# Maximum pass: the diagonal blocks of the source product cleared by VectorE instead of GpSimd

### What is the reference?

```python
node_adj_norm = node_adj.at[idx, idx].add(-dn)     # both adjacencies are adj, diagonal removed
edge_adj_norm = edge_adj.at[idx, idx].add(-de)
node_support = node_adj_norm @ h                   # the "source product" of the maximum pass
for each of 3 heads:
    hW = h @ W
    att = where(edge_adj > 0, e_plus[None, :], NEG_INF)
    att = where(edge_adj < 0, e_minus[None, :], att)
    att = softmax(att, axis=1)
    edge_support += att * edge_adj @ hW
```

### What was edited?

The clear leaves GpSimd's program and goes to VectorE's, to the head of step n, before that step's waits and maxima. It waits for the same transfer and raises the same semaphore. TensorE gets one wait more before the heads pass, on a count that GpSimd raises at the kernel's start.

```diff
@@ GpSimd, maximum pass
                 for g in range(G):
                     n = G * q + g
-                    if g == q:
-                        pool.wait_ge(loaded[4 + q % 4], 16 * (landed[PASS_MAX] + 2 * q + q // 4 + 1))
-                        d = diagonal_blocks(4 + q % 4)
-                        pool.tensor_tensor(d, d, not_i[:].unsqueeze(1).broadcast_to([P, B, P]), ALU.mult)\
-                            .then_inc(S["diagonal_ready"], 1)
                     if g % 2:
@@ TensorE, before the heads pass
             pe.wait_ge(S["hw_copied"], T)
 
+            pe.wait_ge(S["probs_free"], 4)
             for k in range(HEADS * STEPS):
@@ VectorE
+            def clear_group(n):
+                q = n // G
+                if n % G == q:
+                    dve.wait_ge(loaded[4 + q % 4], 16 * (landed[PASS_MAX] + 2 * q + q // 4 + 1))
+                    d = diagonal_blocks(4 + q % 4)
+                    v.tensor_tensor(d, d, not_i[:].unsqueeze(1).broadcast_to([P, B, P]), ALU.mult)\
+                        .then_inc(S["diagonal_ready"], 1)
+
@@ VectorE, maxima
                     tile = ring[n % 4]
+                    clear_group(n)
                     no_edge, not_positive_edge = even_masks[n // 2 % 2], odd_masks[n // 2 % 2]
```

### Where does the old version spend its time?

How to read it: one execution, slowest core, us unless ns; L and a number is a source line. 1 busy time by engine, 2 the same in 40 slices (tenths; PEclk the granted TensorE clock), 3 DMA queues, 4 the chain that set the end, 5 groups by cost and what they waited for, 6 DMA issues and landing times.

```text
span 2574.3 us, 18910 instructions
## 1 busy us (share of the span) xinstructions
PE 2204.8 (86%) x6172; PEld 970.3 (38%) x6172; DVE 1904.8 (74%) x2520; ACT 1484.5 (58%) x1577; POOL 177.6 (7%) x263
## 2 busy tenths in 40 slices
PE   6776656565499999999999869993799999999999
PEld 4232222222244444444444434441233334444444
DVE  8998999999998888888986755889999992000000
ACT  3016999999977777777775723331788873001000
POOL 2001111121110000000000010111000000000000
PEclk8587877777799999999999979996899999999999
DMA  9999999899663333334313049994666668998995
GB/s 358 386 386 399 345 344 343 319 338 391 237 246 120 116 127 122 119 117 127 123 42 131 1 138 355 357 361 144 230 228 214 214 210 294 302 301 295 309 312 178
DMA packets 182560, 622.80 MB, mean 242 GB/s; under 512 B 13696, under 2 KB 28512, under 8 KB 139712
## 3 DMA queue, kind: packets, MB, share of 16 engines
q1 hardware_dynamic: 163520, 552.94, 62.1%
q0 software_dynamic: 18944, 68.68, 7.3%
HBM read 592.00 MB, written 29.56 MB: 241 GB/s over the span
## 4 chain that ended last, share of the span: by engine, by line
PE 63%; DVE 14%; ACT 5%; issue 4%; POOL 0%; DMA 0%; DVEq 0%; ACTq 0%
PE bank L719 25%; PE bank L911 17%; PE bank L815 9%; PE bank L865 8%; DVE arena L1701 7%; PE bank L870 2%; ACT arena L1072 2%; DVE arena L1912 1%; DVE arena L1602 1%; DVE arena L2043 1%; ACT arena L1061 1%; DVE arena L1985 1%; DVE arena L1398 0%; ACT arena L1175 0%; PE bank L738 0%
## 5 line engine op out<-in xcount | busy, mean ns | idle before, releaser
L719 PE MATMUL bank<-arena 128*128 128x512 f32 x1536 | 661.5, 593 | 12.0 <-DVE arena L1770 12.0
L911 PE MATMUL bank<-arena 128*128 128x512 f32 x1024 | 442.0, 592 | 0.3 <-ACT arena L1273 0.3
L1701 DVE CUSTOM_DVE_ANT_0 arena<-arena 128x2048 f32<-128x2048 uint8 x192 | 434.8, 2317 | 7.8 <-issue 5.9
L1770 DVE TENSOR_TENSOR arena<-arena 128x2048 f32<-128x2048 f32 x192 | 433.7, 2286 | 4.5 <-ACT arena L1104 2.6
L719 PEld LDWEIGHTS bank<-arena 128*128 128x128 f32 x1536 | 292.2, 190 | 380.7 <-issue 380.2
L699 PE MATMUL bank<-arena 128*128 128x512 f32 x512 | 264.2, 671 | 165.7 <-POOL arena L473 138.4
L1072 ACT ACTIVATE arena<-arena 128x2048 f32<-128x2048 f32 x192 | 382.3, 1996 | 14.0 <-DVE arena L1701 12.7
L1104 ACT ACTIVATE arena<-arena 128x2048 f32<-128x2048 f32 x127 | 242.7, 1912 | 139.0 <-DVE arena L1759 139.0
L2063 DVE TENSOR_TENSOR arena<-arena,bank 128x512 f32<-128x512 f32 x8 | 5.3, 686 | 415.7 <-PE bank L885 415.7
L911 PEld LDWEIGHTS bank<-arena 128*128 128x128 f32 x1024 | 193.4, 190 | 238.3 <-issue 237.7
L865 PE MATMUL bank<-arena 128*128 128x512 f32 x512 | 238.7, 609 | 10.7 <-DVE arena L2043 10.6
(11 more groups left out here) (275 smaller groups left out, 2147.9 us busy)
## 6 DMA issues: line engine op xcount, KB each, us to landing
arena<-in_adjT SPq DMA_DIRECT2D x384, 1024.0 KB, 7.2
arena<-in_adj SPq DMA_DIRECT2D x128, 1024.0 KB, 5.3
mask_d<-arena POOLq DMA_DIRECT2D x64, 256.0 KB, 6.3
arena<-mask_d POOLq DMA_DIRECT2D x32, 512.0 KB, 8.0
arena<-hw_d SPq DMA_DIRECT2D x64, 192.0 KB, 2.3
hw_d<-hw_c POOLq DMA_DIRECT2D x32, 192.0 KB, 4.3
arena<-nm_d POOLq DMA_DIRECT2D x6, 1024.0 KB, 10.0
arena<-gat_d POOLq DMA_DIRECT2D x4, 1024.0 KB, 5.7
```

What stands on the lines that cost most here:

```text
L719: last = pe.matmul(banks[B * half + b][:], hw_ring[n % HRING][:, h * C:(h + 1) * C], probs[k % 4][:, b * CH:(b + 1) * CH], start=(t == 0 a ...
L911: last = pe.matmul(banks[spec_banks[half][b]][:], stationary[:, t, :], ring[slot][:, b * CH:(b + 1) * CH], start=(t == 0), stop=(t == T - 1))
L1701: v.tensor_tensor_reduce(logits[k % 3], mask, e_row, FAR_UNIT, FAR, ALU.add, ALU.min, NMF[:, col:col + 1])\
L1770: v.tensor_tensor(probs[k % 4], probs[k % 4], ring[k // HEADS % HRING], ALU.mult)\
```

### What were the times without the change?

| quantity | value |
|---|---|
| time, median of 3 runs | 2573.88 us (2573.55 to 2575.95) |
| the profiled execution | 2576.09 us, span in the profile 2574.3 us |
| maximum pass | about 212 to 696 us of the span |
| PE busy over the span | 2204.8 us, 86% |
| DVE busy over the span | 1904.8 us, 74% |
| ACT busy over the span | 1484.5 us, 58% |
| POOL busy over the span | 177.6 us, 7% |

### Did it help?

New time over old: 1.0038, so close to no change.

| | before | after |
|---|---|---|
| time, median | 2575.35 us (2573.55 to 2576.09) | 2584.82 us (2583.41 to 2586.55) |
| ratio to before | | 1.0038, 95% interval 1.0028 to 1.0048 |
| span of the profiled execution | 2574.3 us | 2582.6 us |
| steady part of the heads pass begins (40 matmuls without a gap) | 710.85 us | 718.38 us |
| the 192 maxima of the pass, mean of one | 2317 ns | 2282 ns |

Both medians are over six runs, those of before among them the three shown above. The change costs 9.5 us. The two traces put 7.5 us of the spans' 8.3 us ahead of the heads pass, so the loss is made in the maximum pass.

The account below looks back on a forecast made before the run. VectorE was taken to set the maximum pass's pace, just ahead of ScalarE (60.00 and 59.55 of 60 us busy). The sum 2573.9 - 2.5 + 2 gave about 2573 us, with 0 to 1 us allowed for other groups; range 2568 to 2579.

Parts of the forecast that it names:

- my sum: Whole forecast: 2573.9 us, less 2.5 for the exchange of clears, plus 2 at the pass's end, about 2573 us.
- What goes: Maximum pass: eight GpSimd clears, 1.38 us each, stop holding VectorE; 6.5 us saved, 9 us at most.
- What comes: Maximum pass: eight clears added to VectorE at 693 ns each, 5.5 us; net on VectorE -1 to -3.5 us.
- How late the clear comes: Last tile: VectorE reaches its head just before GpSimd's store at 682.23; TensorE's group starts near 682.9 instead of 678.98.
- About 2 us at the end of the pass: Last group ends at 689.3, projection near 690; ScalarE's weight copy, at 687.73 before, waits for it: about +2 us.
- The other groups "mostly absorbed": Same lateness at the other seven groups, mostly absorbed by TensorE's idle time and three logits buffers: 0 to 1 us.
- My way to the other side: ScalarE stopped 2 to 3 us at four odd-numbered diagonal groups, without slack: about 2581 us; slower by over 0.2%, chance 0.20.

### Why was the prediction wrong?

The prediction was 2573 us, no measurable change; the kernel took 2584.82 us against 2575.35 us, 9.5 us slower. The main cause is the place of the clear in time. TensorE gets the diagonal group late, the projection of the head weights stands behind that group in its program, ScalarE's copy waits for the projection (17.5 us in seven waits, 2.1 us before), and VectorE, which sets the pace, waits for ScalarE's buffers (9.3 us in front of its maxima, 1.9 us before). The runs show it: the changed kernel with its clears one step earlier took 2571.14 us, 13.7 us less, and with its clears as late as ever but the projection issued ahead of the group it took 2571.28 us. In my sum's terms, the exchange of clears brought 4.3 us, the end of the pass cost 4.0 us and the six groups before it 9.7 us, where I had 2.5, 2 and 0 to 1 us.

**What goes: GpSimd's hold on VectorE, 6.5 to 9 us. Right.** In the trace before, each of the eight clears made one VectorE operation longer, six maxima and two mask operations, by 8.5 us together. The kernel with neither clears nor waits took 2568.19 us against 2575.44 us before, so GpSimd's clears had cost 7.2 us in all.

**What comes: eight clears on VectorE, 5.5 us, for a net gain of 1 to 3.5 us, 2.5 in the sum. Right for the busy time, too small for the gain.** They lasted 0.68 us each, so VectorE's busy time fell by 8.5 - 5.5 = 3.0 us. With the clears one step early the exchange brought 4.3 us (2571.14 against 2575.44 us). Of the 5.5 us only 3.0 reached the end (2571.14 against 2568.19 us without clears). A likely reason is that ScalarE, nearly as full, set part of the pace; no run shows this alone. I also passed over a wait in the trace before: at one step GpSimd's clear was itself late, and ScalarE waited 2.12 us for the projection. With early clears this wait is gone. It may be what makes the gain larger than 3.0 us; no run shows it. It is the same chain as the one that cost the time after.

**How late the clear comes: wrong, the first failed step.** I took the head of the last step from GpSimd's mask store at 682.23 us and put the group's start at 682.9, 3.9 us later than it had been. But that store was released by an increment that stands alone in VectorE's program, and this increment ran ahead of the work in front of it. The first maximum of that step began at 685.34 us in the trace before. In the trace after, the same store starts at 686.31 us, and the clear that precedes the increment in the program starts at 688.49 us (start us, us, engine, line):

```profile
686.28 2.28 DVE L1706 CUSTOM_DVE_ANT_0 arena<-arena 128x2048 f32<-128x2048 uint8 x1
686.31 0.54 POOL L472 DMA_DIRECT2D mask_d<-arena  x1 [5.23 <-DVEq L1680]
...
688.49 0.68 DVE L1594 TENSOR_TENSOR arena<-arena,not_i 128x512 f32<-128x512 f32 x1
...
689.32 5.50 PE L694 MATMUL bank<-arena 128*128 128x512 f32 x8 [20.72 <-DVE arena L1594]
...
694.66 0.81 PE L681 MATMUL bank<-arena,hT_t 128*128 128x384 f32 x2
...
695.50 0.49 ACT L1038 ACTIVATE hw_c<-bank 128x384 f32<-128x384 f32 x1 [3.59 <-PE bank L681]
```

Measured against the step's first maximum, TensorE's last group began 6.4 us ahead before (678.98 against 685.34) and 0.2 us behind after (689.32 against 689.10): 6.6 us later, not 3.9.

**About 2 us at the end of the pass: the right mechanism, too small.** With only the last clear put one step early the kernel took 2580.84 us, so the end costs 4.0 us against 2584.82 us. The chain of waits after runs as I had drawn it (start us, us, what):

```profile
688.56 0.62 DVE arena L1594
...
689.32 5.50 PE bank L694 x8
694.82 0.66 PE bank L681 x2
...
695.50 0.50 ACT hw_c L1038
...
696.28 2.14 DMA hw_d<-hw_c
```

**The other groups "mostly absorbed", 0 to 1 us: wrong, and the largest error.** They cost 9.7 us (2580.84 us with only the last clear early, 2571.14 us with all of them early). I counted on TensorE's idle time and on three logits buffers. Idle time ahead of a late group can't help what is behind it, and the buffers cover ScalarE only while it has time to win a delay back. It had next to none: 59.55 of 60 us busy, a figure that I quoted and didn't apply. ScalarE's seven waits after lasted 3.25, 0.72, 3.91, 1.72, 3.93, 0.36 and 3.59 us. The four long ones are the odd-numbered groups, where a single group stands between the clear and the projection; at the even-numbered ones two groups stand between them, but the copy comes a step later. My way to the other side said just this, four stops of 2 to 3 us and 2581 us; it was the case that happened, to which I had given a chance of 0.20, and its stops were a little too short.

**Whether it is the lateness or VectorE's added work.** Lateness: without a clear on any engine, but with TensorE starting the groups as late, the kernel took 2579.23 us against 2568.19 us. And with the clears left on GpSimd, but held back until VectorE had finished the step before, it took 2601.31 us; there GpSimd's stores and loads came later too.

What stays open: how the 9.7 us divide over the six steps, since only the last was moved alone.

### What carries over to other kernels?

When work moves to another engine, ask first when its result will now be ready, and only then what it costs; here the two costs were priced about right, and the time by which the result came later decided. Then walk down the consumer's program and list everything that stands behind the late instruction. Here TensorE's projection needed nothing from the late group and was delayed with it; issuing it ahead of the waiting group was worth 13.5 us. And if two engines are both busy nearly all the time, as here (60.00 and 59.55 of 60 us), expect a stop of either to reach the end.

### What did the runs show of the hardware?

- **An increment that stands alone overtakes VectorE's work.** GpSimd's store, released by such an increment, started at 277.39 us in the trace after, while the clear that stands ahead of the increment in the same program started at 279.59 us; at the last step it was 686.31 and 688.49 us. An increment attached to an instruction came at that instruction's end: TensorE started 0.14 us after the clear's end (689.18 to 689.32 on the chain).
- **GpSimd and VectorE hold one another up on these operations.** In the trace before, with GpSimd's clear at 273.21 us, a maximum took 3.25 us instead of 2.28, a mask operation took 2.48 us instead of 1.22 beside the clear at 345.13 us, and the mean of all maxima fell from 2317 to 2282 ns when GpSimd no longer cleared. The Trainium skill, page "SBUF — State Buffer", section "SBUF: two separate sides", calls the port pair that the two share an exclusive lock, held for the whole instruction, and names VectorE operations with two SBUF inputs against a GpSimd operation that reads SBUF; by that rule, the trace agrees, since both inputs of the maximum lie in SBUF, and the 3.25 us are 0.97 more than 2.28 where the two overlapped for 1.10 us. The stop also goes the other way: in the kernel with late clears on GpSimd a maximum began 0.17 us before the clear and kept its 2.28 us, while the clear took 3.13 us where the eight before had a median of 1.38 us. Which of the two is held can't be told from the starts in the trace: before, a maximum began 0.21 us ahead of its clear (616.62 against 616.83 us), and there the maximum took 3.54 us and the clear only 1.17.
- **The late group runs in large part at the low clock.** TensorE sat idle for 20.72 us before the last group after. In the windows view of the changed kernel (window, length, busy us of PE, PEld, DVE, ACT and POOL, granted clock, DMA share, GB/s):

```profile
680.00:689.30 9.30, 0.00 (x0) 0.02 (x1) 9.30 (x10) 9.30 (x10) 1.61 (x3) 0.50 0.77 226
689.32:694.82 5.50, 5.50 (x9) 2.48 (x10) 5.46 (x5) 2.59 (x4) 0.00 (x0) 0.66 0.80 334
728.00:760.00 32.00, 32.00 (x77) 14.18 (x76) 29.94 (x20) 25.94 (x15) 9.42 (x14) 1.00 0.58 209
```

  While it was idle the granted clock was 0.50 (1.2 GHz), over the group's 5.50 us it was 0.66 in the mean, and 1.00 (2.4 GHz) in the heads pass. Eight such matmuls without idle time before them took 3.60 us (at 280.77 us in the kernel with early clears), so the group is about 1.9 us longer than it would be at the high clock, an estimate from these two rows. It was no shorter before (6.39 us for the last group after 13.80 us of idle time), so its own length is not what changed; after the change ScalarE waits for it.
